# Wide attention: values projected ahead of queries and keys, evicted ahead of VectorE's background, into one of two buffers

### Which function is being tuned?

```python
# L1 attention; B, S, HIDDEN = 4, 1024, 256; NUM_HEADS, HEAD_SIZE = 16, 64
qkv = x @ W_qkv + b_qkv                                   # 256 -> 3072
Q, K, V = ...                                             # (B, S, 16, 64) each
scores = einsum('bqhi,bkhi->bhqk', Q, K) / 8 + mask       # mask: -10000 above the diagonal
vals = einsum('bkhi,bhqk->bqhi', V, softmax(scores))
return vals.reshape(B, S, 1024) @ W_out + b_out
```

### Which lines change?

On TensorE the value projection becomes the first of the three, into `pA[1]`; queries go to `pA[0]` and then keys to `pA[1]`, once the values are evicted. DVE evicts the values before its background at the head of the group. `vs` becomes two buffers that alternate by group, since the last value product of group G - 1 is issued behind the new projection. One of the buffers lies where the weights `wqn` of a later stage are loaded, so that load waits for the last product of group 6.

```diff
-        vs = cut(7168, N).rearrange("p (t d) -> p t d", d=P)
+        vs = [cut(lo, N).rearrange("p (t d) -> p t d", d=P) for lo in (10240, 7168)]
...
-                            mm = pe.matmul(r[rows, 0:P], vs[:, kb, rows], prT[:, u % 4, kb * P:kb * P + P],
+                            mm = pe.matmul(r[rows, 0:P], vs[G % 2][:, kb, rows], prT[:, u % 4, kb * P:kb * P + P],
...
                     if G:
+                        pe.wait_ge(s["e"], G * 16 - 1)
+                    pe.wait_ge(s["w"], (G + 1) * 48)
+                    for t in range(NT):
+                        for k in range(KC):
+                            mm = pe.matmul(pA[1][:, t * P:t * P + P], hT[:, k, t * P:t * P + P],
+                                           wq[:, k, 2 * P:3 * P], start=(k == 0), stop=(k == KC - 1))
+                    mm.then_inc(s["pj"], 1)
+                    if G:
                         pe.wait_ge(s["e"], G * 16)
-                    pe.wait_ge(s["w"], (G + 1) * 48)
                     for w in range(2):
+                        if w:
+                            pe.wait_ge(s["ev"], G + 1)
                         for h in range(2):
...
                     at("wide", g * 17)
-                    pe.wait_ge(s["eqk"], G * 3 + 2)
-                    for t in range(NT):
-                        for k in range(KC):
-                            mm = pe.matmul(pA[0][:, t * P:t * P + P], hT[:, k, t * P:t * P + P],
-                                           wq[:, k, 2 * P:3 * P], start=(k == 0), stop=(k == KC - 1))
-                    mm.then_inc(s["pj"], 1)
                     pe.wait_ge(s["eqk"], G * 3 + 3)
                     scores(G, 0)
-                    pe.wait_ge(s["ev"], G + 1)
                     scores(G, 1)
...
                 wide(b, at)
+                filled(("o", b * 8 + 6, 7))
                 sp.dma_start(wqn, wqkv[2]).then_inc(pj[2]["wn"], 16)
...
-                    act.wait_ge(s["pj"], G * 3 + 1)
+                    act.wait_ge(s["pj"], G * 3 + 2)
...
-                    act.wait_ge(s["pj"], G * 3 + 2)
+                    act.wait_ge(s["pj"], G * 3 + 3)
...
                         inverse(G - 1)
+                    v.wait_ge(s["w"], (G + 1) * 48)
+                    v.wait_ge(s["pj"], G * 3 + 1)
+                    v.tensor_tensor(vs[G % 2][:, :, :], pA[1][:, :].rearrange("p (t n) -> p t n", n=P),
+                                    bv_bc[:, :].unsqueeze(1).to_broadcast([P, NT, P]), ALU.add).then_inc(s["ev"], 1)
                     at("wide", g * 17)
-                    v.wait_ge(s["w"], (G + 1) * 48)
-                    v.wait_ge(s["pj"], G * 3 + 3)
-                    v.tensor_tensor(vs[:, :, :], pA[0][:, :].rearrange("p (t n) -> p t n", n=P),
-                                    bv_bc[:, :].unsqueeze(1).to_broadcast([P, NT, P]), ALU.add).then_inc(s["ev"], 1)
                     rowmax(G, 0)
```

### Where does the old version spend its time?

How to read it: one execution, slowest core, us unless ns; L and a number is a source line. 1 busy time by engine, 2 the same in 40 slices (tenths; PEclk the granted TensorE clock), 3 DMA queues, 4 the chain that set the end, 5 groups by cost and what they waited for, 6 DMA issues and landing times. The chain is left out here.

```text
span 5838.9 us, 83299 instructions
## 1 busy us (share of the span) xinstructions
PE 4476.5 (77%) x30341; PEld 2883.7 (49%) x30341; DVE 4088.3 (70%) x8423; ACT 2741.7 (47%) x6039; POOL 1903.6 (33%) x1563
## 2 busy tenths in 40 slices
PE   4445468998777678999777688999867686999766
PEld 2333345666533454666533454666533453666334
DVE  5999967888787756888788656888798645223630
ACT  2434423766244443666445351666445350554333
POOL 2555521444323420444333430444332430000001
PEclk7565679999788799999879788999978797999888
DMA  3000001000301120000211121000031111000312
GB/s 126 11 12 9 18 22 25 13 19 15 58 12 65 45 102 22 13 13 24 42 29 36 70 72 56 13 13 13 20 60 37 63 38 48 11 11 10 64 66 71
DMA packets 113333, 213.58 MB, mean 37 GB/s; under 512 B 25729, under 2 KB 70633, under 8 KB 109553
## 3 DMA queue, kind: packets, MB, share of 16 engines
q1 hardware_dynamic: 104736, 190.94, 12.1%
q0 software_dynamic: 6144, 16.79, 0.9%
q10 hardware_dynamic: 2048, 0.53, 0.0%
HBM read 154.38 MB, written 49.73 MB: 35 GB/s over the span
## 5 line engine op out<-in xcount | busy, mean ns | idle before, releaser
L1536 DVE MAX8 vals<-work 128x8 f32<-128x128 f32 (+7 forms) x1536 | 1080.2, 743 | 0.2
L1925 POOL TENSOR_SCALAR keep<-ssb,vals 128x128 bf16<-128x128 f32 (+7 forms) x512 | 875.5, 1722 | 0.0
L480 PE MATMUL ring<-ident,pr 128*128 128x128 f32 x2031 | 438.0, 338 | 424.5 <-POOL pr L1930 388.8
L1550 DVE MATCH_REPLACE8 work<-vals,work 128x128 f32<-128x128 f32 (+7 forms) x1024 | 750.5, 739 | 0.0
L1912 POOL TENSOR_TENSOR pool_step<-ones 128x2 f32<-128x2 f32 x256 | 49.6, 194 | 2104.9 <-DVE vals L1536 2104.1
L585 PE MATMUL pA<-SC 128*128 128x512 f32 (+3 forms) x1536 | 623.4, 516 | 77.7 <-DVE SC L1698 39.2
L1930 POOL TENSOR_TENSOR pr<-keep,pr 128x128 f32<-128x128 bf16 (+7 forms) x512 | 647.8, 1287 | 0.0
L480 PEld LDWEIGHTS ring<-ident,pr 128*128 128x128 f32 x2031 | 302.5, 174 | 557.5 <-POOL pr L1930 413.9
L1536 DVE MAX8 vals<-ssb 128x8 f32<-128x128 f32 (+7 forms) x512 | 363.2, 751 | 288.6 <-ACT ssb L1146 274.0
L1684 DVE TENSOR_REDUCE nmax<-pA 128x1 f32<-128x512 f32 (+7 forms) x512 | 383.2, 748 | 249.8 <-PE pA L586 249.4
L1158 ACT ACTIVATE prT<-ring 128x512 f32<-128x512 f32 (+1 forms) x675 | 335.9, 500 | 378.5 <-PE ring L480 377.3
(11 more groups left out here) (262 smaller groups left out, 8638.8 us busy)
## 6 DMA issues: line engine op xcount, KB each, us to landing
SC<-in_w SPq DMA_DIRECT2D x64, 512.0 KB, 7.1
stage<-parts SPq DMA_DIRECT2D x384, 64.0 KB, 2.4
parts<-SC SPq DMA_DIRECT2D x72, 256.0 KB, 2.8
SC<-parts SPq DMA_DIRECT2D x144, 128.0 KB, 7.8
SC<-in_wqkv SPq DMA_DIRECT2D x32, 384.0 KB, 2.9
rows_out<-SC SPq DMA_DIRECT2D x92, 128.0 KB, 1.7
SC<-rows_in SPq DMA_DIRECT2D x20, 512.0 KB, 3.9
SC<-in_ffn_we SPq DMA_DIRECT2D x4, 2048.0 KB, 10.2
```

The lines of the kernel that those rows point to most:

```text
L480: mm = pe.transpose(r[:, blk % 4 * P:blk % 4 * P + P], pr0[:, p % 2, blk * P:blk * P + P], ident[:, :])
L1536: m = v.max(vals0[:, y, i, 8 * n:8 * n + 8], src[:, lo:hi])
L1550: done[i] = cht.mark(v.match_replace(out=work0[:, lo:hi], in_to_replace=vals0[:, y, i, 8 * n:8 * n + 8], in_values=src[:, lo:hi], imm_valu ...
L1925: pool.tensor_scalar(keep0[:, lo:hi], ssb0[:, p % 2, lo:hi], vals0[:, p % 2, i, TOPK - 1:TOPK], None, ALU.is_ge).then_inc(s["k"], 1)
```

### How fast was the old version?

| what | value |
|---|---|
| median of 3 runs | 5842.03 us (5838.97 to 5842.33) |
| profiled execution, its own time | 5840.8 us |
| its span | 5838.9 us |
| busy: TensorE (PE) / DVE / ACT / POOL | 77% / 70% / 47% / 33% of the span |
| stretch 930 to 1210 us (wide, with background) | PE 257.48, DVE 230.56, ACT 185.65 us busy of 280 |
| stretch 5020 to 5350 us (wide and after, last batch) | PE 316.09, DVE 90.17, ACT 190.24 us busy of 330 |
| granted TensorE clock in these two stretches | 0.98 and 1.00 |

### What did the forecast say?

The prediction took TensorE's own order to set the pace at each group's head. 18 us gained in 20 groups less 9 us lost in 6 gave 9 us gained: 5833 us, 8 times in 10 between 5810 and 5853.

### Did it help?

Run time went up by 0.98%.

| | before | with the change |
|---|---|---|
| median | 5840.65 us (5838.97 to 5842.33, 4 runs) | 5896.81 us (5895.31 to 5902.33, 4 runs) |
| span of the profiled execution | 5838.9 us | 5895.0 us |

The change makes the kernel slower: the ratio is 1.0098, 95% interval 1.008 to 1.0115, 56 us.

A forecast was written before the change was run, and what follows sets the result against it.

The forecast's parts named there:

- The eviction: Head of the groups: value eviction between projection and units no longer delays DVE and TensorE, about 0.9 us a group gained.
- With slack there, the full gain comes through.: Head background: DVE finished early and waited (219.8 us in 26 groups), so 20 groups gain 0.9 us each, 18 us.
- 1.5 us lost in 6 groups: Groups 1 and 3, first three batches: DVE's mid-background stop for scores ends 3.84 us later; 9 us lost in all.
- The way to a slower kernel that was named: All four odd groups take DVE's shift, never won back: 12 x 2.5 us lost, 12 to 18 gained elsewhere, 5857 us.

### Why was the prediction wrong?

The prediction said: about 9 us faster, 5833 us, at most 5853. The kernel with the change takes 5896.81 us instead of 5840.65 us.

**The main cause** is that the value projection lost its place behind the work that the background (the other attention that runs beside the groups) does at the head of a group, ahead of its units. That work passes from TensorE to ScalarE and on to VectorE. Before, TensorE projected the values (3.73 to 3.84 us) right behind its own share of that work, and in this time and that of the eviction behind it the other two engines finished theirs. Projected first, the values no longer stand there: TensorE reaches the scores, finishes them and then sits idle until ScalarE or VectorE is through. With this one move alone, values ahead of the background but still behind queries and keys, the kernel took 5901.06 us, 56 us more than before, as much as the whole change. With the head's background emptied, the changed order was 29 us faster than the old one (5916.11 us against 5945.09 us). With the whole change kept and the first two units taken ahead of the head, it took 5849.46 us, within the noise of the kernel before, 5844.94 us beside it.

**The eviction.** The prediction took the eviction out of the path for about 0.9 us a group, 18 us in 20 groups. The mechanism was right: nothing waits for the eviction any more, and the keys' projection never waits for it. Where there is no background, in the last batch, a group takes 50.06 us instead of 50.77 us, 0.71 us less.

**"With slack there, the full gain comes through."** This is the step that failed. It read VectorE's wait for the value projection (219.8 us) as slack, which holds for VectorE. It did not ask what ScalarE did in those 3.8 us. In the head of group 4 ScalarE was free only 0.31 us before the group's first exponential; with the change that exponential starts 4.37 us after its row maximum did (2587.58 - 2583.21), and TensorE sits idle for 4.49 us. So TensorE's own order no longer set the pace there. Groups 2, 4 and 6 of the first three batches, forecast to gain, lost 24.7 us, 19.2 of them in group 4; group 2 came out 0.7 us better.

**"1.5 us lost in 6 groups", groups 1 and 3, with 5 and 7 even.** The mechanism, VectorE's stop for scores that are copied later, was right, and its time too: forecast at 1142.48 for a group whose TensorE began at 1126.59, it ended at 1143.05 in a group that began 0.83 us later. The size was not. VectorE needed 6.29 us from there to the first row maximum (1149.34 - 1143.05), not 5.10: one small instruction on the way took 2.13 us instead of 0.86. And the forecast ended at that row maximum: TensorE, idle for 3.82 us, then did the scores of unit 2 at a granted clock of 0.50, in 3.35 us instead of 1.77 us. A group 1 lost 3.5 us, a group 3 4.6 us and a group 5 4.3 us on average over three batches; of these four only group 7 gained, 0.6 us. Groups 1 and 3 thus lost 24.1 us where the sum had 9, and groups 5 and 7 11.0 us where it had none.

**The way to a slower kernel that was named**, VectorE's shift in all four odd groups, had 30 us of loss there and came to 5857 us. These groups lost 35.2 us; groups 2, 4 and 6, which it let gain, lost as well.

**What stays open.** No run separates the lower clock. The traces bound its part in TensorE's own work: in groups 1 to 7 of the first three batches, which grew by 59.8 us, TensorE's busy time, as the profile models it, rose by some 17 us for the same work, and its idle time by 42.5 us. The clock does not explain the sign: with the head emptied, the order of the change spent more time at 1.2 GHz in these groups than the old one (103.6 against 77.1 us) and was faster.

### What carries over to other kernels?

An operation that an engine runs between two dependent pieces of work may be what hides the other engines' share of the first piece. Before moving it, look at each engine between that piece and the next one, and at how long before its next use it comes free: 0.31 us, as for ScalarE here, is no slack, however long another engine waits. When a chain is moved out from in front of one consumer, it stands in front of the next: taking two units ahead of the background brought back all but 4.5 of the 56 us and still left group 4 with a loss of 10.8 us over three batches.

### What did the runs show of the hardware?

Issuing four 4 KB DMAs kept ScalarE from any other work for 2.71 us. They stand in the head of group 4, and there ScalarE was late by more than this with the change (its first exponential waited 3.40 us behind the row maxima); what the kernel would take without them was not tested.

A tiny instruction of VectorE, `nmx` on 128x2 elements, took 2.13 us in group 3 with the change, where it took 0.86 us before. With the change it ended at 1146.64, and a tensor operation of GpSimd that had begun 0.24 us ahead of it ended at 1146.61. In the trace of the changed kernel 12 of these instructions began under that operation of GpSimd on 128x1024 elements, and all 12 ended 0.02 to 0.03 us behind it. The 0.86 us of before ended so too, 0.03 us behind another operation of GpSimd. With the change the 26 that began with no GpSimd work running took 0.17 us each. The Trainium skill, "SBUF — State Buffer", section "Who interferes with whom", says that VectorE in a two-port mode and GpSimd share a pair of ports that whoever issues first holds for its whole instruction. These rows agree with the wait for the whole instruction; no run here shows which ports or which mode it was.

After idle times of 4.49 and 3.82 us TensorE ran at 1.2 GHz, and the same four score matmuls took 3.35 us instead of 1.77 us: such a wait is paid twice here, in its own length and in the slower work behind it.
